# Graph layer and routed experts: POOL adds pairs of adjacency chunks ahead of TensorE's column sums

**Trace summary.** The page is one execution under the profiler, slowest core; times in us unless marked ns, Lnnn a source line. Parts: engine busy times, 40 slices in busy tenths (PEclk is TensorE's granted clock), DMA queues, the critical chain, the costliest instruction groups (busy, mean ns, idle before and its releaser), DMA issues.

```text
span 508.2 us, 15240 instructions
## 1 busy us (share of the span) xinstructions
PE 475.4 (94%) x4272; PEld 431.8 (85%) x4273; DVE 346.4 (68%) x1525; ACT 268.1 (53%) x810; POOL 266.9 (53%) x302
## 2 busy tenths in 40 slices
PE   4999999999999999979999999999999999999940
PEld 2479787868787878979999999999999999999930
DVE  4447787969797988867667765545555557777735
ACT  3433465646464646646565555555555555555520
POOL 3000017575757574767577777776554454554430
PEclk9999999999999999989999999999999999999985
DMA  8967499989786852927778888698777798999549
GB/s 297 419 257 297 168 335 336 383 319 331 252 327 213 320 172 79 285 93 205 222 224 253 232 231 226 195 276 231 207 213 213 225 287 269 334 330 308 173 159 324
DMA packets 70958, 129.88 MB, mean 256 GB/s; under 512 B 10496, under 2 KB 38400, under 8 KB 66688
## 3 DMA queue, kind: packets, MB, share of 16 engines
q1 hardware_dynamic: 59088, 106.63, 65.5%
q0 software_dynamic: 8448, 17.45, 9.5%
q10 hardware_dynamic: 3376, 5.24, 2.9%
HBM read 98.21 MB, written 22.69 MB: 238 GB/s over the span
## 4 chain that ended last, share of the span: by engine, by line
PE 75%; DVE 10%; DMA 7%; issue 3%; SPq 3%; ACT 1%; DVEq 0%; POOL 0%; POOLq 0%
PE bank L732 23%; PE bank L746 23%; PE bank L614 15%; DMA adj_sb<-in_adj_t 5%; PE bank L601 4%; PE bank L579 4%; PE bank L722 3%; DMA adj_sb<-expert_out 1%; PE bank L528 1%; DVE z_sb L1112 1%; DVE z_sb L1109 1%; DVE top_at L1154 1%; SPq L357 1%; PE bank L536 1%; DVE z_sb L1124 1%
## 5 line engine op out<-in xcount | busy, mean ns | idle before, releaser
L479 POOL DMA_INDIRECT routed<-payload,slot x128 | 131.2, 1025 | 130.4 <-DVE slot L1203 84.0
L501 POOL DMA_INDIRECT expert_out<-adj_sb x136 | 131.1, 964 | 92.8 <-ACT adj_sb L928 65.7
L732 PE MATMUL bank<-w_sb,adj_sb 128*128 x1088 | 145.5, 277 | 0.2 <-issue 0.2
L746 PE MATMUL bank<-adj_sb 128*128 128x128 f32 x1088 | 144.5, 276 | 0.0
L614 PEld LDWEIGHTS bank<-proj_sb,adj_sb 128*128 128x128 f32 x1024 | 122.9, 192 | 15.3 <-issue 3.3
L732 PEld LDWEIGHTS bank<-w_sb,adj_sb 128*128 128x128 f32 x1088 | 133.0, 193 | 1.3 <-issue 0.6
L746 PEld LDWEIGHTS bank<-adj_sb 128*128 128x128 f32 x1088 | 133.2, 193 | 0.0
L614 PE MATMUL bank<-proj_sb,adj_sb 128*128 128x128 f32 x1024 | 126.6, 276 | 0.3 <-DVE proj_sb L1089 0.3
L1435 DVE TENSOR_SCALAR adj_sb<-bank,adj_sb 128x128 f32<-128x128 f32 x272 | 82.9, 346 | 54.3 <-PE bank L746 53.4
L928 ACT ACTIVATE adj_sb<-adj_sb 128x128 f32<-128x128 f32 x136 | 54.6, 402 | 111.8 <-DVE adj_sb L1424 111.8
L934 ACT ACTIVATE adj_sb<-bank,adj_sb 128x128 f32<-128x128 f32 x272 | 82.7, 353 | 0.6 <-PE bank L746 0.6
(11 more groups left out here) (131 smaller groups left out, 357.8 us busy)
## 6 DMA issues: line engine op xcount, KB each, us to landing
adj_sb<-in_w1b_t SPq DMA_DIRECT2D x136, 258.0 KB
adj_sb<-in_adj_t SPq DMA_DIRECT2D x32, 1024.0 KB, 6.6
adj_sb<-routed SPq DMA_DIRECT2D x136, 65.0 KB
adj_sb<-expert_out SPq DMA_DIRECT2D x14, 512.0 KB
x<-in_x SPq DMA_DIRECT2D x8, 512.0 KB, 6.4
x_t_sb<-in_x_t SPq DMA_DIRECT2D x8, 512.0 KB, 6.8
x<-z_sb SPq DMA_DIRECT2D x8, 512.0 KB, 5.3
out<-x ACTq DMA_DIRECT2D x7, 512.0 KB, 4.7
```

The lines of the kernel that those rows point to most:

```text
L479: pool.indirect_dma_start(routed[:, :], bass.IndirectOffsetOnAxis(ap=slot[:, par, k, t:t + 1], axis=0), payload[:, par, k, t, :], None).th ...
L501: pool.indirect_dma_start(expert_out[:, :], bass.IndirectOffsetOnAxis(ap=dest[:, s:s + 1], axis=0), y_out[:, s, :], None).then_inc(returne ...
L732: m = pe.matmul(bank[6 + (c + 1) % 2][:, 0:D], h_t[:, (c + 1) % 2, j * P:(j + 1) * P], w2_sb[:, cols(col + j * D, D)], start=(j == 0), sto ...
L746: m = pe.matmul(bank[2 * (c % 2) + half][:, j * P:(j + 1) * P], w1[:, (c + 1) % R, n * P:(n + 1) * P], rt_t[:, (c + 1) % 2, :], start=True ...
```

**Old kernel.**

- median of the three runs: 508.67 us
- the profiled execution: 510.21 us, span 508.2 us
- TensorE matmuls, busy: 475.4 us (94%)
- VectorE, busy: 346.4 us (68%)
- POOL, busy: 266.9 us (53%)
- chain of waits that ended last, TensorE's share: 75%, DMA 7%
- busy in 180 to 200 us: TensorE, VectorE, POOL: 19.39, 17.61, 14.00 us
- DMA share in 80 to 100 us and in 180 to 200 us: 1.04 and 0.36
- L579, column sums, over the span: 29.9 us of matmuls, 512 instructions

**Reference program.**

```python
def gnn(x, adj):                       # x: layer-normed, adj: (8, 1024, 1024) f32
    in_degrees = jnp.sum(adj, axis=-1)
    norm = jnp.power(in_degrees + 1e-06, -0.5)[..., None]
    f_hom = jnp.einsum('bnd,de->bne', x, theta) * norm
    f_hom = jnp.einsum('bnm,bmd->bnd', adj, f_hom) * norm
    f_het = jnp.einsum('bnd,de->bne', x, W_h)
    gate = jax.nn.sigmoid(jnp.einsum('bnd,de->bne', x, W_t) + b_t)
    return jax.nn.elu(gate * f_hom + (1.0 - gate) * f_het)

def ffn(x):                            # x: layer-normed
    scores = jnp.einsum('bsd,ed->bse', x, Wg) + bg
    topk_scores, topk_idx = jax.lax.top_k(scores, 2)          # 2 of 8 experts
    combine = jnp.sum(softmax(topk_scores)[..., None] * one_hot(topk_idx, 8), axis=-2)
    for e in range(8):
        h = jax.nn.relu(jnp.einsum('bsd,hd->bsh', x, W1[e]) + b1[e])     # hidden 512
        out += combine[..., e:e + 1] * (jnp.einsum('bsh,dh->bsd', h, W2[e]) + b2[e])
    return out

x = x + gnn(layernorm(x), adj)
x = x + ffn(layernorm(x))
```

**Modification.** For batches 2 to 7, POOL adds chunks 0 and 1, and chunks 2 and 3, of the adjacency into two buffers of 128 x 1024. TensorE sums the columns of chunks 4 to 7 first and then of the two pair sums: six operands and not eight. The adds of batch 2 stand ahead of POOL's first scatter; those of batch b + 3 stand behind the first four scatters of batch b. The pair sums lie in the space of w2, so w2 is loaded when the last column sums are done.

```diff
--- before.py
+++ after.py
@@ -68,6 +68,8 @@
     QT = 4
 
     QN = N // QT
+
+    PAIRS = 2
     GP = P // QT
 
 
@@ -95,6 +97,8 @@
         b_gate_sb = sb("b_gate_sb", [P, D])
         b_router_sb = sb("b_router_sb", [P, NE])
         w2_sb = sb("w2_sb", [P, NE * H])
+
+        pair_sum = w2_sb[:, 0:PAIRS * N].rearrange("p (s n) -> p s n", s=PAIRS)
         ident = sb("ident", [P, P])
         ones_f = sb("ones_f", [P, P])
         centring = sb("centring", [P, P])
@@ -209,6 +213,7 @@
         turned, x1_t_ready = sem("turned"), sem("x1_t_ready")
         deg_rows_summed, deg_rows_ready = sem("deg_rows_summed"), sem("deg_rows_ready")
         deg_summed = sem("deg_summed")
+        pairs_added = sem("pairs_added")
         projected, proj_read = sem("projected"), sem("proj_read")
         gate_biased, gate_ready = sem("gate_biased"), sem("gate_ready")
         hom_ready, hom_read = sem("hom_ready"), sem("hom_read")
@@ -328,7 +333,6 @@
             load_adj(1, 1)
             step(0, 0, prev=False)
             step(1, 1)
-            sp.dma_start(w2_sb[:, :], w2_t).then_inc(s_wexp, 16)
             sp.dma_start(b2_sb[:, :], b2).then_inc(s_bias, 16)
             sp.wait_ge(spares_ready, 1)
             for j in range(SPARE):
@@ -340,6 +344,8 @@
             step(B - 4, 0)
             step(B - 3, 1, nxt3=False)
             step(B - 2, 0, nxt2=False, nxt3=False)
+            sp.wait_ge(deg_rows_summed, B)
+            sp.dma_start(w2_sb[:, :], w2_t).then_inc(s_wexp, 16)
 
             def entries(tab, at, n, most):
 
@@ -486,11 +492,30 @@
                 pool.iota(pad_rows[:, :, D:D + 1].bitcast(I32), pattern=[[P, NE], [0, 1]],
                           base=K * TOK, channel_multiplier=1).then_inc(pads_ready, 1)
 
-            scatter(0, 0, 0, range(K * T))
+            def add_pair(b, par, r, n):
+
+                pool.wait_ge(adj_loaded[par][n], 16 * (r + 1))
+                if not isinstance(b, int) or b >= 3:
+                    pool.wait_ge(deg_rows_summed, b)
+                held()
+                chunk = [adj_sb[:, par, c * N:(c + 1) * N] for c in (2 * n, 2 * n + 1)]
+                pool.tensor_tensor(pair_sum[:, n, :], chunk[0], chunk[1], ALU.add).then_inc(pairs_added, 1)
+
+            def scatter_and_add(b, par, r):
+
+
+                scatter(b, par, r, range(0, 4))
+                for n in range(PAIRS):
+                    add_pair(b + 3, 1 - par, r + 1 + par, n)
+                scatter(b, par, r, range(4, K * T))
+
+            for n in range(PAIRS):
+                add_pair(2, 0, 1, n)
+            scatter_and_add(0, 0, 0)
             pad_ids()
             with pool.Fori(1, B // 2 - 1) as i:
-                scatter(2 * i - 1, 1, i - 1, range(K * T))
-                scatter(2 * i, 0, i, range(K * T))
+                scatter_and_add(2 * i - 1, 1, i - 1)
+                scatter_and_add(2 * i, 0, i)
             scatter(B - 3, 1, B // 2 - 2, range(K * T))
 
 
@@ -571,13 +596,18 @@
 
                 if not isinstance(b, int) or b >= 3:
                     pe.wait_ge(slots_ready, b - 2)
-                for c in chunks:
-                    if c % 2 == 0:
+                paired = 0 if isinstance(b, int) and b < 2 else PAIRS
+                parts = [c for c in chunks if c >= 2 * paired] + [-1 - n for n in range(paired)]
+                for c in parts:
+                    if c == -1:
+                        pe.wait_ge(pairs_added, PAIRS * (b - 1))
+                    if c >= 0 and c % 2 == 0:
                         pe.wait_ge(adj_loaded[par][c // 2], 16 * (r + 1))
+                    of = adj_sb[:, par, c * N:(c + 1) * N] if c >= 0 else pair_sum[:, -1 - c, :]
                     for j in range(QT):
-                        at = c * N + j * QN
-                        m = pe.matmul(deg_rows_ps[j * GP:(j + 1) * GP, :], ones_f[:, 0:GP], adj_sb[:, par, at:at + QN],
-                                      start=(c == 0), stop=(c == T - 1), skip_group_check=True)
+                        m = pe.matmul(deg_rows_ps[j * GP:(j + 1) * GP, :], ones_f[:, 0:GP], of[:, j * QN:(j + 1) * QN],
+                                      start=(c == 2 * paired), stop=(c == (-paired if paired else T - 1)),
+                                      skip_group_check=True)
                 if chunks[-1] == T - 1:
                     m.then_inc(deg_rows_summed, 1)
```

**Effect.** Change in run time: +4.4%.

The changed kernel takes 533.38 us (median of four runs, 530.81 to 534.02) beside 510.05 us for the kernel before. The ratio is 1.044, with a 95% interval of 1.0409 to 1.0471. The profiled execution took 534.02 us, with a span of 531.8 us against 508.2 us.

The account below looks back on a forecast made before the run. TensorE was taken as the bound: 5 x 2.1 = 10.5 us lost in batches 3 to 7, less 0.9 us in batch 2 and 0.8 us of adjacency wait, +8.8 us and some more for hold-ups; predicted 518 us, range 511.5 to 524.

Parts of the forecast that it names:

- the main term: Column sums of batches 3 to 7: TensorE waits 3.0 us for POOL, saves 0.9 us; 5 x 2.1 = 10.5 us lost.
- The price of an add: POOL's add of 1,024 columns: estimated at twice a memset of 0.954 us, 1.9 us, within one to three times.
- the two operands saved: TensorE's column sums: two operands of eight fewer, 0.92 us a step, 5.5 us in six batches.
- the adjacency wait that vanished: Loading w2 later takes 2 MB out of the stretch where TensorE waited 0.78 us for an adjacency; 0.8 us back.
- Batch 2 gives 0.9 us back: Batch 2's column sums: its adds come early, so the saved operands give 0.9 us back.
- the mutual hold-up: VectorE's operations with two operands and POOL's adds hold each other up: some more time, no number given.
- w2 and the way to a gain: w2's late load costs nothing; if adds are done before TensorE asks, 5.5 + 0.8 us is gained: 502.4 us.
- TensorE is the bound: Where the change acts, TensorE is busy the whole 20 us window and works in order; any wait is lost.

**Why the prediction was wrong.**

The prediction was 518 us, in a range up to 524 us; the kernel takes 533.4 us, and 510.05 us before. The direction and the mechanism of the main term were right, the size was not: 8.8 us forecast, 23.3 us measured. The kernel became slower because TensorE stood 17.9 us waiting for POOL's pair sums, and because behind each of these five waits it ran at half its clock, which cost 8 to 9 us more. The prediction had the first and left out the second.

**The main cause, TensorE waits for POOL's pair sums: right, and shown.** The prediction followed POOL's order, four scatters and then two adds, and found TensorE ready first in batches 3 to 7, by 3.0 us each. The trace has 3.57, 3.55, 3.73, 3.66 and 3.41 us, 17.9 us in all where 15 were forecast. With the adds issued as they are but TensorE summing all eight chunks and so not waiting there, the kernel took 516.85 us and not 533.38. With the adds cut from 1,024 columns to 256 and all else in place, the waits for POOL fell to 0.9 us and the kernel took 509.25 us, beside 512.49 us for the kernel before on the same chip.

**The price of an add: a mis-sized term.** It was estimated as twice a memset of POOL, 1.9 us. It is 2.41 us, 2.5 times the 0.954 us of the memset. That is 1.0 us more per step, in part made up as the adds started 5.1 to 5.4 us behind the first scatter, and not the 5.6 us that the prediction had. The Trainium skill, "GPSIMD Engine Reference", section 3.1, gives about 2.6 cycles an element for an add of two inputs; the 2.2 us estimated from it lay nearer, and the measured 2.41 us decides.

**The clock behind the wait: missing, and the largest error.** This is the step that failed: the sum counted a wait as its own length, and put the clock behind it at nothing. But after each wait TensorE ran at 1.2 GHz for about 3.5 us (granted clock 0.50 to 0.54 from 147 to 150 us, busy throughout). Taking the waits (17.9), the two operands saved (5 x 0.92 = 4.6) and the adjacency wait that vanished (1.0) out of the 21.4 us that batches 3 to 7 lost leaves 17.9 - 4.6 - 1.0 = 12.3, so 9.1 us. With TensorE kept busy in the waits by column sums that are thrown away, the clock stayed at 1.00 there, the five stretches took 8.1 us less, and the kernel took 528.13 us, with more work.

**Batch 2 gives 0.9 us back: wrong.** It lost 2.0 us. The adds came early enough for TensorE, but two VectorE operations with two operands in SBUF ended only after the add beside them (2.88 us for 1.22 us, 2.79 us for 0.69 us), TensorE then waited 0.91 us for the degrees, and the new order of the chunks met an adjacency still on its way (1.52 us). With the adds cut to 256 columns both operations had their usual length and the wait for the degrees was gone; with no adds at all the wait for the adjacency stayed (1.72 us). The prediction named the mutual hold-up, but gave it no number, and did not look at the order of the chunks.

**w2 and the way to a gain.** The late load costs nothing, as forecast: alone it gave a ratio of 0.998 (0.996 to 1.001), and the wait of 0.78 us was gone from its trace. That TensorE is the bound and gets back what it saves was half right: with six operands and no adds the kernel took 0.990 of the time before, and its steps became 0.34 to 0.48 us shorter and not 0.92, as TensorE now waited for VectorE's copy of the degrees. That the adds would only have to come earlier was wrong too: placed ahead of the scatters they took TensorE's wait for POOL to zero, and the kernel still took 529.55 us, with 18.6 us of waits for VectorE in place of 0.9 us.

The forecast's 8.8 us and the profiled executions, up to the transposes of batch 7, add up as follows: waits 17.9 for 15, clock 9.1 (what is left over in the sum) for 0, batch 2 +2.0 for -0.9, the saved operands -4.6 as forecast, the adjacency -1.0 for -0.8, and 0.3 us that lay ahead of batch 2; together 23.7 us.

**What to carry to other kernels.**

Before work is moved from a busy in-order engine to an idle one, lay both engines' timelines of one step over each other: the result must be ready when the first engine comes to it, at the measured price of the operation on the second. A wait in the middle of a dense TensorE stretch is to be counted with the half clock behind it; here a wait of 3.6 us cost 5.4 us on average. And an add on POOL that reads two operands from SBUF can also be paid for on VectorE: look at what VectorE runs beside it first, and cut the add short enough to fit (0.74 us did, 2.41 us did not).

**What the runs showed of the hardware.**

POOL's adds held VectorE up far more than I had expected, and VectorE held POOL up much less. VectorE operations with two SBUF operands of 8 columns, 0.18 and 0.17 us in the kernel before, took 5.09 and 5.27 us when two adds ran on POOL; two adds together took 4.67 to 4.81 us in most places and at most 5.32 us. Both have a start 0.3 to 0.5 us ahead of the first add and end with the second, so the operation that begins first in the record is not the one that is done first, and it did not get in between the two adds. Statistics (one operand) ran on beside the adds at their usual 0.87 us. One operand is no guarantee: in the run whose column sums don't wait for the adds, a TENSOR_SCALAR of 16 columns beside an add took 1.36 us for 0.17 us. The Trainium skill, "SBUF — State Buffer", section "Who interferes with whom", says that a VectorE instruction with two SBUF inputs contends with a GpSimd instruction that reads SBUF; these rows agree, with 5.27 us for 0.17 us.

TensorE's clock: after 3.4 to 3.7 us without a matmul it was granted 1.2 GHz for some 3.5 us, and 2.4 GHz again while it worked at that pace; with the same stretch filled by matmuls it was not lowered. The fall does not come at a fixed place behind the wait: in batch 5 TensorE began again at 146.08 us, and the granted clock was 1.00 up to 146.5 us and 0.50 from there. Shorter waits went either way: after 2.28 us the clock was 0.50 from 62 to 64 us in the run in which TensorE summed on through its waits for POOL, and after 2.29 us it stayed at 1.00 (85 to 97 us) in the run with the adds ahead of the scatters.
